# Setup products of an attention kernel in f16 parts, narrow products between them, and three small jobs moved to other engines

## The diff under test

- Wk, Wq, Wv, Wo and the value bias are split in two f16 halves, and the products J_KQ, J_OV and J_VB go from f32 to three f16 products each. The halves of Wk and Wq are made by ScalarE and VectorE, those of Wv by GpSimd, those of the transposed Wo at its copy out.
- TensorE's order becomes: some warming products, J_KQ, context transposes, Wo transposes, keys, J_OV, biases, values. The one-column and nine-column f32 products stand between the wide ones of the second half of the keys and of J_OV.
- The context is loaded as 128-row tiles. The load of expert 0 stands ahead of the later groups of x, those of experts 1 to 3 behind all of x.
- VectorE takes all moments of x without a break, then the low halves of J_OV, then those of expert 1, then the value bias, then those of expert 2, and the rest between the value copies. GpSimd copies the gate columns beside the keys and splits units 44 to 47, half of expert 5.

```diff
...
-POOL_UNITS = tuple(range(0, 8))
+POOL_UNITS = tuple(range(0, 8)) + tuple(range(44, 48))
+SPLITS_AT = (3, 3, 3, 3, 2, 2, 2, 2)
...
         J_KQ = job("both", C)
         J_BIAS = job("dve")
         J_GSUM = job("dve")
-        J_WOT = job("act", C)
         J_CTX = job("both", B)
-        J_OV = job("both", C)
+        J_WOT = job("both", C)
+        J_KEYS = job("act", 2 * C)
         J_U = job("act")
         J_WOG = job("act")
-        J_KEYS = [job("act") for _ in range(C)]
+        J_OV = job("both", C)
         J_WVG = job("act")
-        J_KEYS += [job("act") for _ in range(C)]
+        J_VGB = job("dve")
         J_VB = job("dve")
-        J_VGB = job("dve")
         J_KB = job("act", 2)
+        J_VAL = [job("dve") for _ in range(VG_AT + 1)]
         J_VG = job("dve")
-        J_VAL = job("dve", B)
+        J_VAL += [job("dve") for _ in range(B - 1 - VG_AT)]
...
                 load_group(n)
+            load_expert(0, w_early[0])
             for n in range(NM, NT // M):
-                if n % NM == 0 and n // NM <= NEARLY - 2:
-                    load_expert(n // NM - 1, w_early[n // NM - 1])
                 load_group(n)
-            load_expert(3, w_early[3])
+            sp.wait_ge(pre_mm, J_KQ + C)
+            for e in range(1, NEARLY - 2):
+                load_expert(e, w_early[e])
 
...
+            pool.wait_ge(ld["wv"], 16)
+            pool.wait_ge(pre_mm, J_CTX + B)
+            for e in range(C):
+                link(nc.gpsimd.tensor_scalar(wv_sb[:, e, :], wv_sb[:, e, :], WSCALE, 1.0, ALU.mult, ALU.mult))
+                link(nc.gpsimd.tensor_scalar(wv_split[:, 0, e, :], wv_sb[:, e, :], 1.0, 0.0, ALU.mult, ALU.add))
+                nc.gpsimd.tensor_tensor(wv_split[:, 1, e, :], wv_sb[:, e, :], wv_split[:, 0, e, :], ALU.subtract)\
+                    .then_inc(wv_parts, 1)
+            for n in POOL_UNITS[:NW]:
                 split(n)
...
+            pool.wait_ge(pre_dve, copies("dve", J_GSUM))
+            for c in range(C):
+                nc.gpsimd.tensor_scalar(kvb[:, :, 0, P * c + K:P * (c + 1)],
+                                        wg_mid[:, c:c + 1, 0:E].to_broadcast([P, B, E]), 1.0, 0.0, ALU.mult, ALU.add)\
+                    .then_inc(gates_in, 1)
+            pool.wait_ge(w_early[NEARLY - 2], 32)
             for e in range(E + 1):
                 pool.dma_start(routed[SPAN * e:SPAN * e + P, :], pad_row).then_inc(pad_out, 16)
+            pool.wait_ge(pre_act, copies("act", J_KB + 1))
+            nc.gpsimd.tensor_scalar(bias_rows[0:1, :], key_bias[0:1, :], 1.0, 0.0, ALU.mult, ALU.add).then_inc(bias_parts, 1)
+            for n in POOL_UNITS[NW:]:
+                split(n)
...
+                act.wait_ge(wkq_in[c], 32)
+                for part, w in ((wk_split, wk_sb), (wq_split, wq_sb)):
+                    nc.scalar.activation(part[:, 0, c, :], w[:, c, :], ACT.Copy, scale=WSCALE).then_inc(wkq_high, 1)
...
+                for m, (part, w) in enumerate(((wk_split, wk_sb), (wq_split, wq_sb))):
+                    dve.wait_ge(wkq_high, 2 * c + m + 1)
+                    nc.vector.scalar_tensor_tensor(part[:, 1, c, :], w[:, c, :], WSCALE, part[:, 0, c, :], ALU.mult,
+                                                   ALU.subtract).then_inc(wkq_low, 1)
...
+                n = J_WOT + k
+                low_part(n, [woT[:, h, k, :] for h in range(2)], bank[n % 8][:, :], WSCALE)
...
+            def ov_low(k):
+                low_part(J_OV + k, [ov[:, h, k, :] for h in range(2)], bank[(J_OV + k) % 8][:, :], 1.0 / WSCALE)
+
+            for k in range(C):
+                ov_low(k)
+            dve.wait_ge(rows_split, 1)
+            nc.vector.scalar_tensor_tensor(row_split[:, 1, :, :], row_weights[:, :, :], WSCALE, row_split[:, 0, :, :],
+                                           ALU.mult, ALU.subtract).then_inc(rows_split, 1)
+            n = J_VGB
+            ready(n)
+            nc.vector.tensor_copy(vg_bias[:, :], bank[n % 8][:, 0:EM]).then_inc(pre_dve, 1)
+            for n in range(NW, 2 * NW):
                 low(n)
...
-                .then_inc(bias_parts, 1)
-
+            nc.vector.scalar_tensor_tensor(val_bias, bank[n % 8][:, :], 1.0 / (WSCALE * WSCALE), bo_bc, ALU.mult, ALU.add)\
+                .then_inc(pre_dve, 1)
+            dve.wait_ge(pre_dve, copies("dve", J_VB))
+            for n in range(2 * NW, 3 * NW):
+                low(n)
+
+            rest = iter(n for n in range(3 * NW, NEARLY * NW) if n not in POOL_UNITS)
...
-                for m in range(3):
-                    low((NEARLY - 3) * NW + 3 * b + m)
...
+                for _ in range(SPLITS_AT[b]):
+                    low(next(rest))
...
+            pe.wait_ge(consts, 2)
+            for _ in range(NWARM):
+                mm(bank[7][:, 0:P], ones_h[:, :], ones_h[:, :], start=True, stop=True)
...
-                pe.wait_ge(wkq_in[e], 32)
-                for k in range(C):
-                    last = mm(bank[(J_KQ + k) % 8][:, :], wk_sb[:, e, P * k:P * (k + 1)], wq_sb[:, e, :],
-                              start=(e == 0), stop=(e == C - 1))
-                    if e == C - 1:
-                        last.then_inc(pre_mm, 1)
+                pe.wait_ge(wkq_high, 2 * e + 2)
+                for u, v in ((0, 0), (1, 0), (0, 1)):
+                    if u + v:
+                        pe.wait_ge(wkq_low, 2 * e + 1 + v)
+                    for k in range(C):
+                        last = mm(bank[(J_KQ + k) % 8][:, :], wk_split[:, u, e, P * k:P * (k + 1)], wq_split[:, v, e, :],
+                                  start=(e == 0 and u + v == 0), stop=(e == C - 1 and v == 1))
+                        if e == C - 1 and v == 1:
+                            last.then_inc(pre_mm, 1)
...
-                n = J_OV + k
-                free(n)
-                for e in range(C):
-                    last = mm(bank[n % 8][:, :], wv_sb[:, e, P * k:P * (k + 1)], woT[:, e, :],
-                              start=(e == 0), stop=(e == C - 1))
-                    last_u = small(J_U, C * k + e, wk_sb, bq_cols, 1)
-                    last_wog = small(J_WOG, C * k + e, wo_sb, wg_cols, EM)
-                last.then_inc(pre_mm, 1)
-            last_u.then_inc(pre_mm, 1)
...
+                        if h == 1:
+                            last_u = small(J_U, C * c + k, wk_sb, bq_cols, 1)
+                            last_wog = small(J_WOG, C * c + k, wo_sb, wg_cols, EM)
...
+            pe.wait_ge(wv_parts, C)
+            free(J_WVG)
+            wo_cols = [wo_gate[:, e, :] for e in range(C)]
+            for k in range(C):
+                n = J_OV + k
+                free(n)
+                for e in range(C):
+                    for u, v in PARTS:
+                        last = mm(bank[n % 8][:, :], wv_split[:, u, e, P * k:P * (k + 1)], woT[:, v, e, :],
+                                  start=(e == 0 and u + v == 0), stop=(e == C - 1 and u == 1))
+                    if k == 0 and e == 0:
+                        copied(pe, J_WOG)
+                    last_wvg = small(J_WVG, C * k + e, wv_sb, wo_cols, EM)
+                last.then_inc(pre_mm, 1)
+            last_wvg.then_inc(pre_mm, 1)
...
+            pe.wait_ge(bv_parts, 2)
+            for e in range(C):
+                for u, v in PARTS:
+                    last = mm(bank[n % 8][:, :], bv_split[:, u, e:e + 1].to_broadcast([P, P]), woT[:, v, e, :],
+                              start=(e == 0 and u + v == 0), stop=(e == C - 1 and u == 1))
...
```

More of the change, by code:

```diff
@@ L56 @@
 NM = 4
+NWARM = 26
+VG_AT = 4
 Q = 32
+CTX_LAST = B * K - 7 * P
 def need(eng, sem, value):
@@ L245, in build @@
         kq = work[:, rest:rest + C * D].bitcast(F16).rearrange("p (h c n) -> p h c n", h=2, c=C)
-        woT = kvb[:, 0:C, 1, :]
-        bv_bc, bo_cb = (work[:, C * D + D * n:C * D + D * (n + 1)].rearrange("p (c t) -> p c t", c=C) for n in range(2))
+        wk_split, wq_split = (w_of[:, 1, m, :].bitcast(F16).rearrange("p (h c n) -> p h c n", h=2, c=C) for m in range(2))
+        wv_split = work[:, 0:C * D].bitcast(F16).rearrange("p (h c n) -> p h c n", h=2, c=C)
+        woT = kv[:, 0:2 * C * D].bitcast(F16).rearrange("p (c m h n) -> p m h c n", c=C, m=2, h=2)[:, 1]
         val_bias = work[:, C * D + 2 * D:C * D + 3 * D]
@@ L302, in build @@
         ld = {n: sem(f"loaded_{n}") for n in ("wv", "wo", "wg", "bias", "bo", "bg")}
-        ctx_half = [sem(f"ctx_half_{h}_loaded") for h in range(2)]
+        ctx_in_at = [sem(f"ctx_rows_loaded_{h}") for h in range(3)]
         wkq_in = [sem(f"wk_wq_chunk_{c}_loaded") for c in range(C)]
+        wkq_high = sem("wk_wq_hi_done")
+        wkq_low = sem("wk_wq_lo_done")
+        wv_parts = sem("wv_chunks_split")
+        bv_parts = sem("value_bias_split_parts")
         w_early = [sem(f"expert_{e}_loaded") for e in range(NEARLY)]
@@ L460, in load_group @@
                              x_rows[P * M * n:P * M * (n + 1), :].rearrange("(t p) d -> p t d", p=P)).then_inc(xg_in[g], 16)
```

(142 more changed lines are left out.)

68 lines of the change are left out of this document (31 added, 37 removed).

## The computation

```python
xn = layernorm(x)                                  # 8 x 512 x 512
kp, vp, qp = ctx @ Wk.T, ctx @ Wv.T + bv, xn @ Wq.T + bq   # ctx: 8 x 120 x 512
x = x + softmax(qp @ kp.T * 512**-0.5) @ vp @ Wo.T + bo
xf = layernorm(x)
idx = argmax(softmax(xf @ Wg + bg))
x = x + (gelu(xf @ W1[idx] + b1[idx]) @ W2[idx] + b2[idx])
```

## Baseline

| what | value |
|---|---|
| median of three runs | 442.37 us |
| profiled execution, its own time | 439.81 us |
| its span | 437.9 us |
| PE busy | 401.7 us (92%) |
| DVE busy | 319.0 us (73%) |
| ACT busy | 248.8 us (57%) |
| POOL busy | 240.2 us (55%) |
| DMA, mean over the span | 231 GB/s |

### Its profile

How to read it: one execution, slowest core, us unless ns; L and a number is a source line. 1 busy time by engine, 2 the same in 40 slices (tenths; PEclk the granted TensorE clock), 3 DMA queues, 4 the chain that set the end, 5 groups by cost and what they waited for, 6 DMA issues and landing times.

```text
span 437.9 us, 8712 instructions
## 1 busy us (share of the span) xinstructions
PE 401.7 (92%) x2035; PEld 220.8 (50%) x2035; DVE 319.0 (73%) x654; ACT 248.8 (57%) x568; POOL 240.2 (55%) x309
## 2 busy tenths in 40 slices
PE   6989999997999999888887999999999999999880
PEld 2466665465877776664333444444444444444330
DVE  0277658797468887989778677788887879888750
ACT  1251115668788888677453765666555555556530
POOL 5004936601045787687677347665666565677630
PEclk9999999999999999999998999999999999999997
DMA  8999799931735659455898689788889888898510
GB/s 259 235 389 399 268 388 389 397 103 47 268 98 160 192 182 307 173 172 175 232 257 249 172 257 273 227 259 228 256 244 265 236 246 248 253 257 257 172 52 0
DMA packets 77966, 101.18 MB, mean 231 GB/s; under 512 B 9058, under 2 KB 49006, under 8 KB 76135
## 3 DMA queue, kind: packets, MB, share of 16 engines
q1 hardware_dynamic: 69646, 80.74, 60.9%
q0 software_dynamic: 6400, 19.65, 12.6%
q10 hardware_dynamic: 1880, 0.31, 0.4%
HBM read 70.80 MB, written 31.28 MB: 233 GB/s over the span
## 4 chain that ended last, share of the span: by engine, by line
PE 34%; DVE 20%; DMA 17%; issue 9%; SPq 8%; ACT 5%; POOL 3%; DVEq 0%; ACTq 0%; POOLq 0%
DMA work<-hidden_blocks 9%; PE bank L1557 6%; SPq L546 5%; PE bank L1508 5%; PE bank L1492 4%; PE bank L1344 4%; PE bank L1399 4%; DVE expert_weights L1025 3%; DVE expert_weights L1169 3%; DVE key_bias_then_xn L1164 3%; DMA hidden_blocks<-work 3%; PE bank L1560 3%; PE bank L1484 2%; DMA expert_weights<-in_x 2%; ACT expert_weights L787 2%
## 5 line engine op out<-in xcount | busy, mean ns | idle before, releaser
L1557 PE MATMUL bank<-expert_weights 128*128 x312 | 73.8, 379 | 5.6 <-DVE expert_weights L1169 4.1
L740 POOL DMA_INDIRECT out_x<-keys_values_then_rows_b x39 | 41.8, 1072 | 66.1 <-DVE keys_values_then_rows_b L1256 60.6
L1557 PE MATMUL bank<-expert_weights,ey_bias_split_then_geluT 128*128 x312 | 75.0, 384 | 2.9 <-DVE ey_bias_split_then_geluT L1250 2.9
L922 ACT ACTIVATE work<-work,b_columns 128x128 f32<-128x128 f32 x148 | 47.3, 390 | 17.6 <-DVE work L1245 11.8
L916 ACT ACTIVATE work<-bank 128x512 f32<-128x512 f32 x37 | 22.1, 596 | 59.4 <-PE bank L1560 52.9
L1245 DVE STREAM_TRANSPOSE work<-work 128x512 f32<-128x512 f32 x37 | 42.6, 1152 | 18.1 <-DMA work<-hidden_blocks 18.0
L1557 PEld LDWEIGHTS bank<-expert_weights 128*128 128x128 f16 x312 | 30.4, 98 | 44.6 <-issue 10.8
L1557 PEld LDWEIGHTS bank<-expert_weights,ey_bias_split_then_geluT 128*128 128x128 f16 x312 | 30.7, 98 | 40.6 <-issue 5.8
L787 ACT ACTIVATE expert_weights<-expert_weights 128x512 f16<-128x512 f32 x56 | 33.9, 624 | 22.8 <-DVE expert_weights L1025 19.0
L734 POOL TENSOR_TENSOR keys_values_then_rows_b<-keys_values_then_rows_b 128x512 f32<-128x512 f32 x31 | 42.3, 1365 | 8.2 <-POOL keys_values_then_rows_b L726 8.2
L703 POOL DMA_INDIRECT routed_rows<-work,slot_index x32 | 32.6, 1019 | 20.1 <-DVE slot_index L1114 11.8
(11 more groups left out here) (206 smaller groups left out, 721.7 us busy)
## 6 DMA issues: line engine op xcount, KB each, us to landing
expert_weights<-in_L_ffn_W SPq DMA_DIRECT2D x14, 1024.0 KB, 10.0
keys_values_then_rows_b<-routed_rows SPq DMA_DIRECT2D x39, 258.0 KB, 3.1
hidden_blocks<-work SPq DMA_DIRECT2D x37, 256.0 KB
work<-hidden_blocks SPq DMA_DIRECT2D x37, 256.0 KB, 3.5
expert_weights<-in_x SPq DMA_DIRECT2D x16, 512.0 KB, 8.8
expert_weights<-in_x SPq DMA_DIRECT2D x24, 256.0 KB, 3.0
work<-routed_rows SPq DMA_DIRECT2D x72, 64.0 KB
key_bias_then_xn<-routed_rows SPq DMA_DIRECT2D x68, 64.0 KB
```

The source lines that it names most:

```text
L740: pool.indirect_dma_start(out_rows, ids_of, rrow[t.buf][:, 0:D], None, bounds_check=T - 1, oob_is_err=False).then_inc(out_sent[t.buf], 16)
L922: nc.scalar.activation(hid_turned_of(t)[:, P * c:P * (c + 1)], hid_turned_of(t)[:, P * c:P * (c + 1)], ACT.Gelu, bias=b1_cols[:, :, :].rea ...
L1557: mm(o, a[:, c, :], w_split[:, bass.ds(first + (2 * c + h) * D, D)], start=(c == 0 and h == 0 and not begun), stop=False)
```

## Forecast, written ahead of the run

The prediction took TensorE as nearly the only bound ahead of the loop, with VectorE's last low halves needing to come earlier too; TensorE's terms summed to 12 to 14 us gained, giving 429.5 us, range 425 to 435.

## Timing with the edit

New time over old: 0.9708, so faster.

The changed kernel takes 430.11 us (median of 4, 428.8 to 431.38) against 442.58 us before: ratio 0.9708, 95% interval 0.9659 to 0.9757. The profiled execution took 428.8 us, its span is 427.1 us. In a later session it took 433.81 us (median of 6) against 443.1 us (ratio 0.9779, 0.9723 to 0.9834), so the gain is about 9 to 12 us.

What follows compares the result with a forecast made beforehand.

Steps and rivals of the forecast that it cites:

- J_OV (Wv with Wo) and the value bias: Ahead of the loop on TensorE: three f16 products replacing each f32 one gain 5.0 us and 1.0 us.
- J_KQ (Wk with Wq): First TensorE products: 16.18 us in f32 become 10.5 us in f16, but wait for halves, so 3 to 4 us gained.
- The order and the gaps: TensorE ahead of the loop: context transposes not waiting behind Wo save perhaps 2 us, better order closes 1 to 2 us.
- VectorE ends together with TensorE: Ahead of the loop: VectorE's last low halves come at about 94 us, at the same time as TensorE's last value product.
- The moments of x should end near 56 us: VectorE ahead of the loop: with experts 1 to 3 loaded behind x, moments end near 56 us, not 69.5 us.
- The gain reaches the end: Loop and expert tiles keep their work, bound by TensorE or waits inside them, so the gain should reach the end.
- GpSimd's long chain as the way to a slower kernel: GpSimd's chain holds back J_OV, first normalised tile and first scattered rows: 444 us; chance of slower 0.05.

## Looking back

### Why the prediction was right, and where its steps were not

The main cause: the stage ahead of the loop became shorter, and the loop and expert stages kept nearly all of it. The first tile of x is turned at 94.55 us instead of 106.24 us, 11.7 us earlier, and the time fell from 442.58 to 430.11 us, 12.5 us; in a later session the gain was about 9 us. With all three weight products put back to f32 and the rest of the change kept, the first tile came at 100.22 us: the f16 parts give 5.7 us of it, and the new order of jobs, loads and waits with the warming products gives 6.0 us. These parts are shown at the first tile, by one profile each; in device time the kernel with all three products in f32 was only 2.2 us slower than the changed one beside it (435.96 against 433.81 us). The forecast was 429.5 us, with 425 to 435 us as its range.

- **J_OV (Wv with Wo) and the value bias, forecast 5.0 and 1.0 us: right in size, not all of it reached the loop.** An f32 product of 512 columns takes 0.96 us and three f16 ones 0.66 us. With these two jobs put back to f32 TensorE took 5.6 us more from the end of J_KQ to the last value product, and the first tile came 4.7 us later, counted from the same point: in the changed kernel TensorE had 1.76 us of idle time ahead of the first tile, of which 0.83 us was left. VectorE's late work starts with the last part of J_OV and moved with it.
- **J_KQ (Wk with Wq), forecast 3 to 4 us by three f16 products: mis-sized as to its cause.** It ended 3.0 us earlier, but with J_KQ alone in f32 it lost only 1.2 us of that, and with all three products in f32 1.0 us. The f32 products themselves took 14.40 us and 14.25 us there, against 16.18 us before: the warming products in front of them give 2.0 us, which the forecast had not counted. The forecast's 10.5 us for 48 f16 products was reached in one profile of five; in the others they took 12.08 to 13.03 us, and they started 1.1 us later or more than the f32 products did, as they wait for their halves. So the f16 parts here are worth 0 to 2.7 us from run to run, and the agreement of 3.0 us with 3 to 4 us is luck.
- **The order and the gaps, forecast 3 to 4 us for context transposes and waits: right.** In the kernel with all products in f32 the next wide product starts 1.6 us sooner behind the gate sums than before, and 1.9 us of waits ahead of the keys (0.83 us), the key biases (0.34 us) and the gate transposes (0.74 us) are gone, 3.5 us together. There are 0.6 us less idle time ahead of the first tile too; with the 2.0 us of the warming products this makes about 6 us.
- **VectorE ends together with TensorE: right.** The forecast had both at about 94 us; TensorE's last value product ended at 92.79 us and VectorE's last low half at 95.65 us. With gate copies and four low halves given back to VectorE, TensorE stood idle for 4.96 us ahead of the first tile, which came 3.2 us later counted from the end of J_KQ.
- **The moments of x should end near 56 us: right in time.** They ended at 54.7 us instead of 69.7 us. The forecast put no price on them alone. With the loads of experts put back between the groups of x they ended at 63.6 us, and the first tile moved by only 2.3 us, since VectorE waits for J_OV up to 62.4 us in any case. What the other 6.1 us would cost was not measured.
- **The gain reaches the end: mostly, and with some luck.** It was 11.7 us at the first tile, 13.4 us at the third, 12.2 us at the first expert product and 10.8 us at the last. The 1.7 us from the first to the third tile were in no term of the forecast: TensorE's granted clock was 0.60 there before and 1.00 in the changed kernel. In a second session the changed kernel ran from 430.07 to 435.93 us; in the profile with 435.93 us the setup stage was as short, and 5.7 us were lost between the first and the last expert product. VectorE waited 21.7 us there instead of 12.1 us for blocks of the hidden layer to come back by DMA, but the kernel before waited 18.0 us and lost nothing by it, so the cause of the loss stays open. Whether the change makes such losses more frequent is open too: this stretch took 220.7 us in the one profile of before and 222.1 to 227.8 us in the seven others.
- **GpSimd's long chain as the way to a slower kernel: did not come.** GpSimd had Wv's last half ready at 32.5 us, and TensorE asked for it at 49.1 us. Its half of expert 5 ran from 95.2 to 105.7 us, and its next loop work began at 112.9 us.

### What to carry to other kernels

Where two engines end a stage together, shorten both: counted from the end of the first product, undoing TensorE's side cost 4.7 us at the first tile and undoing VectorE's side 3.2 us, while moments of x that end 8.9 us earlier on VectorE were worth 2.3 us at most, because they had mostly become waiting. Price a change of number format at the stretch where it sits: the 0.30 us for each product of J_OV showed in full in TensorE's work, while the products at the start of the kernel gave back about a third of what the rows promised. Judge such a change by milestones in several traces, and compare them from a point behind whatever varies: the first product alone moved them by about 2.5 us with the same code, and a later stage by 5.7 us.

### What the runs showed of the hardware

**The first products can run at about half pace, and how many do differs from run to run.** The same code of J_KQ, the first product, took 12.08, 12.10, 12.97 and 13.03 us, and 10.53 us in the kernel in which gate copies and four low halves were back on VectorE. Groups of PE from 5.5 to 8 us (line, engine, operation, tiles, count, busy us, mean ns of one) of the changed kernel and then of that run:

```profile
L1391 PE MATMUL bank<-expert_weights 128*128 128x512 f16 x7 | 3.2, 630 | 1.2 <-ACT expert_weights L822 1.2
```

```profile
L1390 PE MATMUL bank<-expert_weights 128*128 128x512 f16 x12 | 2.8, 380 | 1.3 <-ACT expert_weights L818 1.3
```

Seven products against twelve in the same stretch, after the same idle time of 1.2 to 1.3 us behind the warming products. All products of the line (count: shortest, median and longest ns, first and last start us), again in the changed kernel and in that one:

```profile
L1391 PE MATMUL bank<-expert_weights x48: 379/379/634, 5.4 to 17.1; 128*128 128x512 f16 x48
its engine sat idle before it (us, times) until:
  ACT expert_weights L822: 2.8, 2
  issue: 1.8, 7
  DVE expert_weights L1036: 0.3, 1
```

```profile
L1390 PE MATMUL bank<-expert_weights x48: 379/379/390, 5.5 to 15.6; 128*128 128x512 f16 x48
its engine sat idle before it (us, times) until:
  ACT expert_weights L818: 3.1, 3
```

So it is not the arrival of the weights or their halves: the time that ScalarE and VectorE held J_KQ up is 2.9 to 3.2 us in all five profiles, while the time put down to issue is 0, 1.8, 2.1, 3.0 and 3.0 us in the order of J_KQ's length. The column of the granted clock reads 1.00 in both, so here only the durations show it. In the kernel before, whose f32 products start cold at 4.34 us, they show a mean of 1084 ns in this stretch and of 592 ns from 11 to 14 us; with J_KQ in f32 behind the warming products the mean is 592 ns in both stretches. The Trainium skill, "TensorE: Matmul & The Clock Gate", Part 1, says that the array starts throttled, that the same kernel shows a different number of slow products from run to run, and that products of 512 columns start every 427 ns at the low level and every 216 ns at the high one; the 10.53 us for 48 products (219 ns each) agree with the latter.

**A longer wait ahead of the first tile can make its start slow too.** The row of the windows after the idle time ahead of the first tile, in the kernel before, the changed one and the one with the experts' loads back between the groups of x:

```profile
108.00:112.00 4.00, 3.97 (x22) 3.66 (x23) 0.53 (x3) 2.25 (x6) 1.23 (x2) 0.60 0.98 312
```

```profile
96.00:100.00 4.00, 3.98 (x33) 3.62 (x34) 1.03 (x5) 3.60 (x8) 3.67 (x6) 1.00 0.91 286
```

```profile
96.00:100.00 4.00, 2.28 (x10) 1.94 (x11) 1.98 (x4) 2.20 (x5) 2.29 (x3) 0.50 0.33 105
```

The granted clock is 0.60, 1.00 and 0.50 (the last is the 1.2 GHz level). All eight profiles, with TensorE's two idle times, ahead of the first tile and behind its first transposes, the granted clock in a window of 4 us there (108 to 112 us in the kernel before, 100 to 104 us in the first two rows, 96 to 100 us in the others), and the time from the first turned tile to the bias product of the third:

| kernel | idle, us | granted clock | first to third tile, us |
|---|---|---|---|
| J_OV and value bias in f32 | 0.83, 0.84 | 1.00 | 6.3 |
| all three products in f32 | 0.83, 0.84 | 1.00 | 6.3 |
| changed, second session | 1.49, 0.84 | 1.00 | 6.3 |
| changed | 1.76, 0.84 | 1.00 | 6.3 |
| J_KQ in f32 | 1.76, 0.84 | 0.66 | 7.9 |
| before | 1.42, 1.16 | 0.60 | 8.0 |
| loads between the groups of x | 3.15, 0.84 | 0.50 | 8.5 |
| gate copies and low halves back on VectorE | 4.96, 1.12 | 0.59 | 9.2 |

The two kernels with the longest idle times start slowly and the two with the shortest don't, though only the kernel before has a later first tile; between 1.4 and 1.8 us the same gap went either way. So the changed kernel gained 1.7 us more at the loop's start than the first tile's own 11.7 us, and that part can be lost again in another execution.
